# Second attention's keys and values spread to the seventh batch; opening loads, VectorE's order and expert splitting rearranged

## What was changed

The load of the third context sequence and the load of the second attention's key weights are issued ahead of the first relative positions. The second attention's keys and values are spread over batches 3 to 6, four to six halves a batch becoming four (two in the last), and `w2` is asked for at the end of batch 6. In each unit VectorE's `gather` and the normalisations come directly behind the scores. Four experts of tile 0 in place of six stay in plain float32; the weights are split in another order and earlier, and some steps of the block of tile 1 come later among the experts.

```diff
 def schedule():
+    s += [("load_context", 2), ("load_wk",)]
     s += relative_group(0) + [("query_parts", 1, 0), ("query_rest", 1, 0)] + relative_group(1)
-    s += [("query_parts", 1, 1), ("query_rest", 1, 1), ("load_context", 2), ("skewed", 0), ("skewed", 1), ("split_context", 1)]
+    s += [("query_parts", 1, 1), ("query_rest", 1, 1), ("skewed", 0), ("skewed", 1), ("split_context", 1)]
...
-               3: both("values", 4) + both("keys", 5) + both("values", 5),
-               4: both("keys", 6) + both("values", 6) + both("keys", 7),
-               5: both("values", 7) + [("load_w2",)]}
+               3: both("values", 4) + both("keys", 5),
+               4: both("values", 5) + both("keys", 6),
+               5: both("values", 6) + both("keys", 7),
+               6: both("values", 7) + [("load_w2",)]}
...
-SECOND_TILE = [0, 0, 1, 1, 2, 3, 4, 4, 5, 5, 6, 6]
+SECOND_TILE = [0, 0, 1, 2, 2, 3, 5, 5, 5, 6, 6, 6]
...
-FIRST_IN_PARTS = 6
+FIRST_IN_PARTS = 4
 SPLITS = list(range(FIRST_IN_PARTS, E)) + list(range(FIRST_IN_PARTS))
-SPLIT_AFTER = [0, 1, 5, 6, 7, 8, 9, 10]
+SPLIT_AFTER = [0, 1, 1, 2, 4, 5, 5, 7]
...
 def attend(fillers, ahead, lags, beside):
...
+        turned, ended, found = ...          (moved up, unchanged)
...
         s += [("scores", v) for v in early]
+        s += [("gather", v // PAIRS) for v in ended]
+        s += [step for step in beside.get(u, []) if step[0] == "norm"]
         if more and r >= 2:
             s += [("relative", PAIRS * more + v) for v in (2 * r - 4, 2 * r - 3)]
...
         for v in turned:
             s.append(("turn_p", v))
...
-        s += [("gather", v // PAIRS) for v in ended] + [("weigh", v // PAIRS) for v in found]
-        s += beside.get(u, [])
+        s += [("weigh", v // PAIRS) for v in found]
+        s += [step for step in beside.get(u, []) if step[0] != "norm"]
...
 # SyncE's queue
-                elif kind == "keys" and step[1:] == (B - 1, 1):
+                elif kind == "load_wk":
                     sp.wait_ge(kv_split, 1)
                     sp.dma_start(wk[:, :, :], chunked(io["L1_WkT"])).then_inc(wk_loaded[1], 16)
```

More of the change, by code:

```diff
@@ L192, in attend @@
         first = u < layer_units
+        turned, ended, found = [[v for layer, lag in enumerate(lags) for v in (u - lag - later,)
+                                 if v // layer_units == layer and (later == 0 or v % PAIRS == PAIRS - 1)] for later in (0, 3, 2)]
         if r == 0 and u < units:
@@ L211, in attend @@
             s += rest[len(rest) * at // SLOTS:len(rest) * (at + 1) // SLOTS]
-        turned, ended, found = [[v for layer, lag in enumerate(lags) for v in (u - lag - later,)
-                                 if v // layer_units == layer and (later == 0 or v % PAIRS == PAIRS - 1)] for later in (0, 3, 2)]
         for v in turned:
```

## The program it belongs to

```python
x = x + tanh(g_xattn[0]) * L0_xattn(layernorm(x), ctx, ctx)   # relative positions, causal, 16 heads of 16
x = x + tanh(g_ffn[0])   * L0_ffn(layernorm(x))               # top 2 of 8 linear experts, Wi[e] @ Wo[e]
x = x + tanh(g_xattn[1]) * L1_xattn(layernorm(x), ctx, ctx)   # masked, 16 heads
x = x + tanh(g_ffn[1])   * L1_ffn(layernorm(x))

def L1_ffn(x):                       # attends across the 4 sequences of one position, then gated experts
    x1 = x + across_attention(layernorm(x))
    h = layernorm(x1)                                  # gates: top 2 of softmax(h @ router.T)
    hmid = gelu(einsum('th,ehf->tef', h, w1))          # 8 experts, 256 -> 512
    return x1 + einsum('tef,efh->th', hmid * gates[:, :, None], w2)
```

## Baseline

| what | value |
|---|---|
| time, median of 3 runs | 316.11 us (315.2 to 318.09) |
| profiled execution: its own time | 315.08 us |
| profiled execution: span of the slowest core | 313.3 us (cores: 307.7 to 313.3) |
| PE (TensorE matmul) busy | 256.2 us, 82% |
| PEld (TensorE weight load) busy | 197.7 us, 63% |
| DVE (VectorE) busy | 189.2 us, 60% |
| ACT (ScalarE) busy | 165.7 us, 53% |
| POOL (GpSimd) busy | 24.4 us, 8% |
| the chain of waits, by engine | PE 47%, DVE 23%, issue 9%, ACT 8%, DMA 7%, SPq 3% |

### Profiler output for the unedited kernel

How to read it: one execution, slowest core, us unless ns; L and a number is a source line. 1 busy time by engine, 2 the same in 40 slices (tenths; PEclk the granted TensorE clock), 3 DMA queues, 4 the chain that set the end, 5 groups by cost and what they waited for, 6 DMA issues and landing times.

```text
span 313.3 us, 5873 instructions; the slowest of 8 cores (307.7 to 313.3 us)
## 1 busy us (share of the span) xinstructions
PE 256.2 (82%) x2080; PEld 197.7 (63%) x2080; DVE 189.2 (60%) x489; ACT 165.7 (53%) x339; POOL 24.4 (8%) x39
## 2 busy tenths in 40 slices
PE   5768889896479767969979678989676997989995
PEld 4526777684358656849867557665452455779895
DVE  1287577655354547463757574796836763589833
ACT  1366176662555353527945345768516460799430
POOL 0552030300000010010000010020002001000000
PEclk9797999999599999998999797999969795999999
DMA  6927999989675923000034039994000000000000
GB/s 152 305 82 186 235 277 296 233 184 359 164 172 164 230 74 137 2 0 2 3 71 142 0 73 266 295 297 148 2 0 2 2 0 0 0 2 12 5 2 17
DMA packets 28683, 35.96 MB, mean 115 GB/s; under 512 B 2800, under 2 KB 20848, under 8 KB 28528
## 3 DMA queue, kind: packets, MB, share of 16 engines
q1 hardware_dynamic: 27920, 34.81, 40.6%
q10 hardware_dynamic: 736, 0.79, 1.0%
HBM read 27.01 MB, written 8.59 MB: 114 GB/s over the span
## 4 chain that ended last, share of the span: by engine, by line
PE 47%; DVE 23%; issue 9%; ACT 8%; DMA 7%; SPq 3%; POOL 2%; DVEq 0%; ACTq 0%
PE bank L780 6%; PE bank L904 5%; PE bank L795 5%; PE bank L767 4%; PE bank L788 4%; PE bank L718 4%; DVE probs L1266 3%; PE bank L883 3%; PE bank L846 3%; PE bank L810 2%; DMA skew<-scr_rel 2%; DMA wv<-in_L_WvT 2%; PE bank L854 2%; DMA x<-in_x 2%; SPq L592 2%
## 5 line engine op out<-in xcount | busy, mean ns | idle before, releaser
L1045 ACT ACTIVATE probs<-probs,small 128x512 f32<-128x512 f32 x64 | 46.0, 719 | 7.9 <-DVE small L1266 7.6
L795 PE MATMUL bank<-const,probs 128*128 128x128 f32 x256 | 39.9, 284 | 4.0 <-ACT turned_p L933 3.2
L933 ACT ACTIVATE turned_p<-bank 128x352 f32<-128x352 f32 (+1 forms) x58 | 30.0, 519 | 18.2 <-PE bank L795 18.0
L795 PEld LDWEIGHTS bank<-const,probs 128*128 128x128 f32 x256 | 30.1, 144 | 12.8 <-ACT probs L1045 5.2
L1266 DVE CUSTOM_DVE_ANT_0 probs<-bank,skew 128x512 f32<-128x512 f32 x32 | 20.8, 688 | 8.6 <-PE bank L718 5.8
L1266 DVE CUSTOM_DVE_ANT_0 probs<-bank,mask_f 128x512 f32<-128x512 f32 x32 | 21.7, 689 | 4.5 <-PE bank L718 4.2
L780 PE MATMUL bank<-wv_high,ctx_high 128*128 128x256 f32 x64 | 19.9, 311 | 3.6 <-DVE attended L1285 2.6
L718 PE MATMUL bank<-keys,query 32*128 32x512 f32 x192 | 18.5, 432 | 3.1 <-DVE small L1266 2.2
L767 PE MATMUL bank<-ctx_high,wk_high 128*128 128x512 f32 x32 | 15.2, 476 | 6.9 <-issue 6.1
L780 PE MATMUL bank<-wv_high,ctx_low 128*128 128x256 f32 x64 | 18.6, 291 | 0.0
L780 PE MATMUL bank<-wv_low,ctx_high 128*128 128x256 f32 x64 | 18.6, 291 | 0.0
(11 more groups left out here) (162 smaller groups left out, 605.5 us busy)
## 6 DMA issues: line engine op xcount, KB each, us to landing
w<-in_w SPq DMA_DIRECT2D x16, 512.0 KB, 11.2
scr_rel<-rel SPq DMA_DIRECT2D x16, 256.0 KB, 6.0
skew<-scr_rel SPq DMA_DIRECT2D x16, 256.0 KB, 6.2
ctx<-in_ctx_T SPq DMA_DIRECT2D x4, 512.0 KB, 9.9
scr_rel<-rel SPq DMA_DIRECT2D x16, 128.0 KB, 4.6
skew<-scr_rel SPq DMA_DIRECT2D x16, 128.0 KB, 5.1
wi<-in_L_WiT SPq DMA_DIRECT2D x8, 256.0 KB, 5.8
wo<-in_L_Wo SPq DMA_DIRECT2D x8, 256.0 KB, 7.0
```

What stands on the lines that cost most here:

```text
L795: mm = pe.transpose(to[:, at - first:at + size], probs[u % 6][:, k * P:(k + 1) * P], const[:, C_IDENT:C_IDENT + P])
L933: ins = eng.tensor_copy(to, src) if on_vector(u) else eng.activation(to, src, ACT.Copy)
L1045: act.activation(probs[u % 6][:, :], probs[u % 6][:, :], ACT.Exp, bias=bias, scale=-1.0, accum_out=acc).then_inc(exp_done, 1)
```

## Timing with the edit

Run time went down by 3.0%.

The changed kernel takes 307.31 us (median of 4 runs, 305.63 to 311.18); the kernel before took 315.99 us beside it (median of 4, 315.2 to 318.09). The ratio is 0.9695, with a 95% interval of 0.961 to 0.9781. The profiled execution took 305.63 us, with core spans from 292.9 to 303.8 us; before they lay between 307.7 and 313.3 us. The source lines shown have shifted by 4 (L784 is L780 of before).

The account below looks back on a forecast made before the run. Bound by stage: TensorE through most of both attentions, transfers in the opening and near 80 us, ScalarE and VectorE at the experts' weight splitting. Terms sum to 9.5 us, 8 after overlaps: 308 us, range 302.5 to 313.5.

Parts of the forecast that it names:

- five savings: Opening 2 us, weights near 80 us 1.5, attention's gather 2.5, spread 0.5, experts 3; sum 9.5 us.
- the two early loads: Third context sequence asked for earlier, about 2 us; second attention's weights near 80 us, about 1.5 us.
- three terms: Attention's gather 2.5 us, spread of keys and values 0.5 us, experts 3 us.
- The opening, forecast at 2 us: First scores wait behind a 7.43 us transfer, queued behind the third context sequence; context going ahead returns about 2 us.
- The weights near 80 us, forecast at 1.5 us: ScalarE still waits 7.41 us for values' weights; request 0.61 us earlier, one load less in the queues: about 1.5 us.
- The gather, forecast at 2.5 us: TensorE stood 2.6 us ahead of values, 1.9 ahead of folded weights; earlier gather saves 2.5 of 4.5 us, without stalling.
- The spread, forecast at 0.5 us: In the attention, spreading keys and values only moves TensorE's work: 0.5 us.
- The later request for `w2`: Asking for w2 later leaves ample time.
- The experts, forecast at 3 us: 271 to 291 us: busy ScalarE and VectorE hold up TensorE; earlier splitting about 2 us, with experts in parts 3 us.
- the two further experts in parts: Two more experts in parts save 0.33 us in the first product, as much estimated in the second: 1.3 us.

## Looking back

### Why the prediction came near, and where its steps missed

The time was forecast as 308 us, from five savings that add up to 9.5 us less some overlap, and came to 307.31. The sum was near, but its terms were not: the two early loads, forecast at 3.5 us together, gave about nothing, and three terms were too small, one of them with the wrong cause. That the total agreed so well is luck.

**The main cause.** Three parts of the change carry the gain, in stretches that follow one another. Lengths are medians over the 8 cores unless a core is named; a `mix` is TensorE's product with the folded expert weights, the gather is VectorE's reading of the weighted sums from their bank, and the split of tile 1's tokens into high and low parts comes ahead of most of that tile's experts.

- VectorE's order. With the gather and the normalisations alone moved, the kernel took 313.4 us, 0.9907 of the time before, and the stretch from first to last folded weight went from 25.8 to 21.3 us. The gather frees one of only two PSUM banks that TensorE's next product needs. On core 0 TensorE stood 6.2 us in this stretch, 3.7 of them for the gather and 1.8 for a normalisation; it then stood 1.4 us. With the gather alone moved the stretch took 22.0 us, so the gather has 3.8 of the 4.5 us. The granted clock is 1.00 there in both.
- The spread. Three halves of keys and values leave the stretch from first to last mix. On core 0, at a granted clock of 0.97, it took 60.9 us with all of the change but the spread and 56.3 with it, for 3.8 us less of TensorE's work. From the last mix to the last gather the same core took 50.4 and then 52.3 us, at 0.90, for 3.2 us more of work. That is 2.7 us net; with the order and the spread alone the kernel took 309.02 and 309.8 us.
- The experts' stage. Changed alone it took 313.85 us, 0.9891 of the time before. From the last gather to the split of tile 1's tokens it became 1.8 us longer, and from there to the last gelu 6.0 us shorter. But TensorE's clock has most of it: from first to last gelu a core took 67.9 us at a granted clock of 0.92 and 63.4 at 0.97 before; with the stage changed it took 63.4 us at 0.97 and 61.1 at 1.00 (one core, 61.1 at 0.97).

**The opening, forecast at 2 us, gave nothing.** This step failed: it took the transfer of the shifted relative positions for what holds the first exponentials. The earlier load did remove that wait, and the first scores came 0.9 us earlier (medians): before, VectorE waited 1.7 to 2.6 us for this transfer on every core ahead of the first scores, and with the opening changed alone on none. But the first exponentials started at 40.8 us and not 40.5. ScalarE, which computes them, first has to copy keys, and it waits 2.9 to 3.2 us for TensorE's product of these keys on every core of both kernels. Core 0 shows it, from the timeline (start us, us, engine, line, what; in brackets the idle time ahead of it and its cause), first the kernel before, then the one with the opening changed alone:

```profile
38.49 0.69 DVE L1266 CUSTOM_DVE_ANT_0 probs<-bank,skew 128x512 f32<-128x512 f32 x1 [1.67 <-DMA skew<-scr_rel]
...
39.45 0.69 ACT L974 ACTIVATE keys<-bank,biases 128x512 fp32r<-128x512 f32 x1 [2.88 <-PE bank L767]
...
40.99 0.71 ACT L1045 ACTIVATE probs<-probs,small 128x512 f32<-128x512 f32 x1
```

```profile
37.37 0.69 DVE L1267 CUSTOM_DVE_ANT_0 probs<-bank,skew 128x512 f32<-128x512 f32 x1 [0.83 <-PE bank L719]
...
39.19 0.69 ACT L975 ACTIVATE keys<-bank,biases 128x512 fp32r<-128x512 f32 x1 [2.90 <-PE bank L768]
...
40.73 0.71 ACT L1046 ACTIVATE probs<-probs,small 128x512 f32<-128x512 f32 x1
```

Here the scores come 1.1 us earlier, the copy of the keys and the exponentials only 0.3.

**The weights near 80 us, forecast at 1.5 us, moved a wait.** ScalarE's own rows show it, from the timeline of the slowest core, first before, then after:

```profile
80.33 1.11 ACT L1023 ACTIVATE wk_high<-wk 128x512 fp32r<-128x512 f32 x1 [5.45 <-DMA wk<-in_L_WkT]
...
84.84 0.63 ACT L1023 ACTIVATE wv_high<-wv 128x512 fp32r<-128x512 f32 x1 [1.86 <-DMA wv<-in_L_WvT]
```

```profile
76.83 1.11 ACT L1027 ACTIVATE wk_high<-wk 128x512 fp32r<-128x512 f32 x1
...
83.87 0.63 ACT L1027 ACTIVATE wv_high<-wv 128x512 fp32r<-128x512 f32 x1 [4.40 <-DMA wv<-in_L_WvT]
...
87.47 1.40 PE L814 MATMUL bank<-turned_p,values 128*32 128x128 f32 x32 [4.80 <-ACT turned_p L937]
```

The wait for the keys' weights, 5.45 us, is gone; the one for the values' weights is 4.40 us and not 1.86. Until it ends ScalarE copies no transposed probabilities, and TensorE stands for 4.8 us. It is so on the other cores too: by the medians the wait for the keys' weights goes from 1.8 us to none, the one for the values' weights from 1.65 to 3.75 us, and TensorE's stand from none to 4.15 us. The split of the values' weights comes 1.9 us earlier, the stretch from it to the first folded weight is 1.45 us longer (8.85 us and not 7.40), and the first folded weight comes only 0.45 us earlier. The Trainium skill, TensorE: Matmul & The Clock Gate, section "Architectural detail: the array is 16× 32×32, not 1× 128×128", says that ScalarE and VectorE take their instructions strictly in order. The trace agrees: a copy of transposed probabilities whose input TensorE had finished at 82.7 us started at 84.41, behind this split, though it needs nothing of the load.

**The gather, forecast at 2.5 us, gave 4.5 with the normalisations.** The direction was right, and it did not stall VectorE. Of the two groups of TensorE's waits that the term counted, only one went, 1.9 us ahead of the folded weights; the other, 2.6 us ahead of the values, stayed at 2.6 us with VectorE's new order alone and came to 4.2 us in the changed kernel, where the 2.5 us ahead of a mix went in turn. The rest came from two waits in the stretch of the folded weights that it had not counted, 1.8 us of the projection for the gather and 1.8 us of the transposed tokens for a normalisation. So the term was too small, and near by luck. The Trainium skill, Perfetto Trace Analysis, section "Identifying Performance Opportunities", reads repeated gaps on the engine that should be saturated as a sign that there may be too little SBUF or PSUM for the next tile. The trace agrees for the ring of two banks: 3.7 us of such gaps, in two, in 25.8 us. An earlier reader removed them, without a third bank.

**The spread, forecast at 0.5 us, gave 2.7 at the same clock.** The step said that it only moves TensorE's work (batches 3 to 5 held six, six and two halves; batches 3 to 6 now hold four, four, four and two). It does, but the stretch that it leaves became 4.6 us shorter and the one that it enters 1.9 us longer. Why the second grew by less than the work that it took in was not isolated: TensorE is busy for 84% of the first stretch and 81% of the second, so the shares do not tell them apart. The later request for `w2` cost nothing, as forecast: no engine waits for it in either profile. Its first load was asked for at 193.1 us and its eighth within 8.2 us of that, while the kernel before, which asked from 191.1 us on, needed 17.3 us to issue them behind `w1`.

**The experts, forecast at 3 us, gave 4.2 net.** This step had the wrong cause. It held that ScalarE and VectorE, busy for 19.52 and 18.59 of the 20 us from 271 us on, make TensorE wait. They hardly do: on core 0 of the kernel before TensorE stands 1.3 us from the split of tile 1's tokens, at 270.4 us, to the last gelu, and is busy for 32.91 of 34.20 us. What changed is the clock ahead of that split. In the kernel before, core 0 (window, length, busy us of PE, PEld, DVE, ACT, POOL, then the granted clock):

```profile
258.00:260.00 2.00, 0.46 (x2) 0.29 (x2) 1.84 (x3) 0.13 (x1) 0.00 (x0) 0.89 0.00 0
260.00:266.00 6.00, 5.53 (x15) 4.12 (x14) 1.03 (x3) 0.38 (x1) 0.79 (x2) 0.50 0.00 0
```

Then core 0 with the experts' stage changed alone, and core 1 of the changed kernel:

```profile
250.00:262.00 12.00, 8.99 (x50) 6.94 (x48) 10.73 (x17) 9.99 (x15) 0.79 (x2) 1.00 0.00 0
```

```profile
250.00:252.00 2.00, 0.54 (x3) 0.20 (x2) 1.60 (x3) 1.29 (x3) 0.33 (x1) 1.00 0.00 0
252.00:254.00 2.00, 1.83 (x15) 1.83 (x16) 2.00 (x3) 1.82 (x3) 0.00 (x0) 1.00 0.00 0
```

Before, TensorE was busy for 0.46 of 2 us, and then ran at 0.50, its lower level of 1.2 GHz. With the stage changed it stays at 1.00, 2.4 GHz, ahead of the split. A lull alone does not decide it: core 1 of the changed kernel was busy for 0.54 of 2 us and kept 1.00. So that the clock held is shown, and why it held is not. From the end of tile 1's attention across sequences to that split, the granted clock was 0.71 or 0.83 on all cores before and 0.91 to 1.00 on all cores with the stage changed. As an estimate, length times the share that the clock lacks of 1.00, the clock accounts for 3.5 of the 4.5 us between 67.9 us at 0.92 and 63.4 at 0.97, and for 1.9 of the 2.3 between 63.4 at 0.97 and 61.1 at 1.00. Which of the stage's three settings does it was not tried, and the forecast named the two further experts in parts as 1.3 us, which no run isolates.

**Why the total agreed.** By the medians of the cores the last gelu starts at 290.2 us and not 303.9, 13.7 us earlier. On the latest core it is 9.9 us (295.1 and not 305.0), and the time fell by 8.7. The changed kernel's cores lie further apart, 292.9 to 303.8 us against 307.7 to 313.3. In its profile two cores ran the last stretch at a lower clock: a product of 12 matmuls took 1.60 us on core 4 and 1.42 on core 0, and the stretch 31.7 and not 28.2 us. So the terms that were too small, the early loads that gave nothing and the spread of the cores made up for one another. Why these two cores ran it at the lower clock wasn't settled.

### What to carry to other kernels

When a ring of buffers is short, look for the instruction that frees one and move it ahead of everything in its engine's order that is not urgent: here 0.2 to 0.3 us instructions of VectorE had cost TensorE 3.7 us. Then read the waits again, as others for the same instruction may stay: here 2.6 us did. Compare stretches and not totals, and compare them at the same granted clock: here 0.2 us given back was 1.9, and 4.2 us won by splitting weights earlier was mostly TensorE's clock. An engine that is busy for 19.5 of 20 us need not be what the others wait for; look at what they wait for. Before a transfer on the chain is shortened, look at what else the next step waits for: here a copy on ScalarE stood behind TensorE at the same time, and one wait only changed its name.

### What the hardware showed that was not expected

TensorE's lower clock came in lumps here, and a core that was spared one in a stretch had it in the next. The last gather to the first gelu of the experts took either about 4.4 or about 7.4 us on a core, hardly anything between: 7.3 to 7.5 on 6 of 8 cores of the changed kernel, on 2 of 8 before. The granted clock was 0.50 to 0.52 there on the long ones and 0.99 to 1.00 on the short ones. From that gelu to the end of tile 1's attention across sequences it was the other way round: 0.99 to 1.00 and 19.9 us on the long ones of the changed kernel, 0.92 and 22.1 us on the short ones. On core 0 of the changed kernel the granted clock was 0.65 from 226 to 234 us, and the first expert's four matmuls took 3.27 us; the second expert's took 1.73.
